# Softmax floats written in one piece each and the loop over key groups written out, in a cross-attention kernel

## The chip, the cores and the metric

The kernel runs on one core of a Trainium2 chip. The metric is the device time of one execution in microseconds (us). The profile is that of one further execution on the same kind of chip, whose span runs from the first to the last instruction of the program.

## The reference

Two blocks with a residual each: a cross-attention with 32 query heads over 8 key/value heads, and a feed-forward of 64 low-rank experts of which 16 are taken per token. All arithmetic is float32. What the change touches is the attention:

```python
x = x + xattn(layernorm(x), ctx, ...)          # (2, 512, 1024)
#   kv = concat([context, latents])            # 1024 + 512 keys
#   q, k, v = projections; q, k = rms_norm(...)
#   scores = einsum("bhgqd,bhkd->bhgqk", qg, k) / sqrt(128)
#   probs  = softmax(scores)
#   out    = einsum("bhgqk,bhkd->bhgqd", probs, v) @ Wo
x = x + experts(layernorm(x), ...)
```

## The kernel before

Float32 precision is had from TensorE by halves: each operand is split into a high part and a low rest, and a product is three matmuls, high by high, high by low, low by high (split_matmul, lines 51 to 53). The program has three stages, one behind the other: the projections, which leave keys, values and queries in DRAM; the attention; and the experts. The change lies in the attention (lines 706 to 1171).

The attention handles 8 key groups (KVH), in each 2 batches by 4 query heads, so 64 heads in all. A head has 512 queries, in 4 tiles of 128, and 1536 keys, in 3 chunks of 512. One query tile against all keys is called a top; there are 4 per head, 32 per group and 256 in all. Every engine runs one program of slots, 96 in a group (BODY): a slot holds one score chunk, one tile of the value product (V) and, in five of six slots, a part of the output projection (3, 3, 2, 2 and 2 matmuls, PARTS). So a top takes three slots. Each engine does in slot s the work of a step that lies some slots back (the LAG constants), so consecutive tops overlap as in a pipeline.

The way of top t:

- TensorE writes its three score chunks into the score buffer ps_s[t % 2], three matmuls each. There are two such buffers, so top t+2 takes that of top t. The order of the chunks is 0, 1, 2; only in the last top of every fourth head (one top in 16) is it 1, 2, 0 (chunks).
- VectorE takes the maximum of each chunk (largest, L1126), and the negated maximum over the three (nm, L1155).
- ScalarE takes the exponential of all 1536 columns in place with their sum (L1077) and scales the sum (L1080); VectorE takes the reciprocal (ri, L1136).
- ScalarE writes the high half of the probabilities as 16-bit floats into p16 (L1087): chunk 0, then chunks 1 and 2. VectorE writes the low half, the scaled value less the high half, as 16-bit floats (low, L1118), with the same two parts.
- SyncE turns each half with a transposing DMA from p16 into pt16 (turn, L890), GpSimd makes float32 of a tile at a time (L933, L935), and TensorE multiplies it by the values (ps_o).

In a slot with both, VectorE runs this order for top t and the next one, called ahead (t+1):

```python
largest(k, ahead, 0)
reciprocal of t                    # waits for the scaled sum
largest(k, ahead, 1)
low(k, t, slice(0, 1))             # waits for the high half's first part
largest(k, ahead, 2); nm of ahead
low(k, t, slice(1, NCH))           # waits for the high half's rest
```

TensorE waits ahead of every score chunk of top t for the low half of top t - 2, counted in two steps a top: `pe.wait_ge(s_lo, tops(k, t - 2, 2) - (1 if c == 0 else 0))`. Chunk 0 needs the first part only, chunks 1 and 2 need both.

The groups are run as run(0), a hardware loop over groups 1 to 7, and run(8), which only finishes what is still open. Each engine has its own such loop.

Of the kernel before, what the change touches and what calls it, by code (L numbers as in the profile page):

```python
# [21 lines left out]
ACT = mybir.ActivationFunctionType  # L22
ALU = mybir.AluOpType
# [10 lines left out]
KVH = 8  # L34
# [4 lines left out]
CW = 512  # L39
# [666 lines left out]
def attention(nc, stores, loads, wo, x, wr_t, acc, ident, p16, stage, hgw, norm, s_wr):  # L706
# [30 lines left out]
    with ExitStack() as ctx:  # L737
# [139 lines left out]
        @block.sync  # L877
        def _(sp):
            sp.sem_inc(s_wst, 32 * GRP)
            for r in range(2):  # L880
                sp.sem_inc(s_thi[r], 8 * TOPS)
                sp.sem_inc(s_tlo[r], 8 * TOPS)

            def turn(k, t, half, ready, done):

                n, i = t // QT, t % QT
                sp.wait_ge((s_chi, s_clo)[half], tiles(k, (n - 2) * KT + KT - 1))
                sp.sem_inc(s_carry, 1)
                sp.wait_ge(ready, tops(k, t, 2))
                sp.sem_inc(s_carry, 1)  # L890
                sp.dma_start(pt16[:, n % 2, half * KT:(half + 1) * KT, i * P:(i + 1) * P],
                             p16[:, t % 2, half, :], transpose=True).then_inc(done[t % 2], 16)

            def run(k):
                for s in slots(k):
                    t = at(k, s, LAG_THI, NCH)
                    if t is not None:
                        turn(k, t, 0, s_hi, s_thi)
                    t = at(k, s, LAG_TLO, NCH)
                    if t is not None:  # L900
                        turn(k, t, 1, s_lo, s_tlo)

            stores_done(sp)
            sp.dma_start(acc[:, :, :], x.rearrange("(t p) d -> p t d", p=P)).then_inc(s_acc, 16)
            run(0)
            with sp.Fori(1, KVH) as k:
                run(k)
            run(KVH)
            sp.wait_ge(s_clo, tiles(KVH, -1))
            sp.dma_start(hgw[:, 0, :].rearrange("p (j n) -> p j n", j=DC),  # L910
                         wr_t.rearrange("(j p) n -> p j n", p=P)).then_inc(s_wr, 16)

        @block.gpsimd
        def _(pool):
            pool.sem_inc(s_wlo, 2 * GRP)
            pool.sem_inc(s_whi, 2 * GRP)
            pool.sem_inc(s_chi, BODY)
            pool.sem_inc(s_clo, BODY)
            pool.sem_inc(s_olo, HB)
            stores_done(pool)  # L920

            def run(k):
                for s in slots(k):
                    y = s - LAG_C
                    if exists(k, y):
                        n, j = y // KT, y % KT
                        if j == 0:
                            for t in range(n * QT + QT - 2, n * QT + QT):
                                pool.wait_ge(s_thi[t % 2], turned(k, t))
                                pool.wait_ge(s_tlo[t % 2], turned(k, t))  # L930
                        pool.wait_ge(s_pv, tiles(k, y - 2))
                        pool.sem_inc(s_carry, 1)
                        nc.gpsimd.tensor_scalar(pt_hi[:, y % 2, :], pt16[:, n % 2, j, :], 1.0, 1.0,  # L933
                                                ALU.mult, ALU.mult).then_inc(s_chi, 1)
                        nc.gpsimd.tensor_scalar(pt_lo[:, y % 2, :], pt16[:, n % 2, KT + j, :], 1.0, 1.0,  # L935
                                                ALU.mult, ALU.mult).then_inc(s_clo, 1)
                    n = at(k, s, LAG_OLO)
                    if n is not None:
                        b, h = n % HB // GRP, n % GRP
                        pool.wait_ge(s_ohi, heads(k, n))  # L940
                        nc.gpsimd.tensor_tensor(o_lo[:, b, h, :], oraw, o_hi(b, h).bitcast(F32),
                                                ALU.subtract).then_inc(s_olo, 1)
                    if w_piece(k, s):
                        back, i = w_piece(k, s)
                        half, h = divmod(i, GRP)
                        cols = slice(half * WHALF, (half + 1) * WHALF)
                        pool.wait_ge(s_wst, k * (32 * GRP) + 32 * GRP * (1 - back) + 16 * (i + 1))
                        pool.wait_ge(s_wo, units(k, (N_WO + GRP - 1 if half == 0 else NB * N_WO - 1)
                                                 - (back + 1) * NB * N_WO))
                        pool.sem_inc(s_carry, 1)  # L950
                        nc.gpsimd.tensor_scalar(wo_hi[:, h, cols], w_raw, 1.0, 1.0, ALU.mult, ALU.mult)\
                            .then_inc(s_whi, 1)
                        pool.wait_ge(s_whi, splits(k, i - back * 2 * GRP))
                        nc.gpsimd.tensor_tensor(wo_lo[:, h, cols], w_raw, wo_hi[:, h, cols].bitcast(F32),
                                                ALU.subtract).then_inc(s_wlo, 1)

            run(0)
            with pool.Fori(1, KVH) as k:
                run(k)
            run(KVH)  # L960

        @block.tensor
        def _(pe):
# [5 lines left out]
            def run(k):  # L969
                for s in slots(k):  # L970
                    y = s - LAG_S
                    if exists(k, y):
                        n, e = y // KT, y % KT
                        i, t = e // NCH, y // NCH
                        c = chunks(n, i)[e % NCH]
                        b, r = n % HB // GRP, n % 2
                        if e == 0:
                            pe.wait_ge(loads.s_q[r], k * (16 * HB) + 32 * (n // 2 + 1))
                        if i == 0 and n % GRP == 0:
                            pe.wait_ge(loads.s_k[c], k * (32 * NB) + 32 * (n // GRP + 1))  # L980
                        pe.wait_ge(s_lo, tops(k, t - 2, 2) - (1 if c == 0 else 0))
                        ks, qs = k_hi[:, loads.key_place(b, c), :], slice(i * P, (i + 1) * P)
                        split_matmul(nc, ps_s[:, t % 2, c, :], q_hi[:, r, qs], q_lo[:, r, qs],
                                     ks, k_lo[:, loads.key_place(b, c), :], True, True).then_inc(s_score, 1)
# [34 lines left out]
                        norm.spread_tensor(pe, SPREAD_AT[s], stage, ps_s[:, 0, 0:2, :])  # L1019

            run(0)
            with pe.Fori(1, KVH) as k:
                run(k)
            run(KVH)

        @block.scalar
        def _(act):
            act.sem_inc(s_exp, TOPS)
            act.sem_inc(s_rs, TOPS)
            act.sem_inc(s_hi, 2 * TOPS)  # L1030
            act.sem_inc(s_oraw, HB)
            act.sem_inc(s_ohi, HB)
            stores_done(act)
# [31 lines left out]
            def run(k):  # L1065
                for s in slots(k):
# [16 lines left out]
                    if t is not None:  # L1083
                        act.wait_ge(s_ri, tops(k, t))
                        act.wait_ge(s_thi[t % 2], turned(k, t - 2))
                        for part in (slice(0, 1), slice(1, NCH)):
                            nc.scalar.activation(p16[:, t % 2, 0, part.start * CW:part.stop * CW],  # L1087
                                                 ps_s[:, t % 2, part, :].rearrange("p c q -> p (c q)"), ACT.Copy,
                                                 scale=ri[:, t % 2:t % 2 + 1]).then_inc(s_hi, 1)
                    n = at(k, s, LAG_O)  # L1090
                    if n is not None:
                        b, h = n % HB // GRP, n % GRP
# [8 lines left out]
                        norm.spread_scalar(act, SPREAD_AT[s], ps_s[:, 0, 0:2, :])  # L1101

            run(0)
            with act.Fori(1, KVH) as k:
                run(k)
            run(KVH)

        @block.vector
        def _(dve):
            dve.sem_inc(s_max, NCH * TOPS)  # L1110
            dve.sem_inc(s_nm, TOPS)
            dve.sem_inc(s_ri, TOPS)
            dve.sem_inc(s_lo, 2 * TOPS)
            dve.sem_inc(s_add, NB * N_WO)
            stores_done(dve)

            def low(k, t, part):
                nc.vector.scalar_tensor_tensor(  # L1118
                    p16[:, t % 2, 1, part.start * CW:part.stop * CW],
                    ps_s[:, t % 2, part, :].rearrange("p c q -> p (c q)"), ri[:, t % 2:t % 2 + 1],  # L1120
                    p16[:, t % 2, 0, part.start * CW:part.stop * CW], ALU.mult, ALU.subtract).then_inc(s_lo, 1)

            def largest(k, t, i):

# [4 lines left out]
            def run(k):  # L1129
                for s in slots(k):  # L1130
# [5 lines left out]
                        nc.vector.reciprocal(ri[:, t % 2:t % 2 + 1], rs[:, t % 2, 1:2]).then_inc(s_ri, 1)  # L1136
                    if ahead is not None:
                        largest(k, ahead, 1)
                    if t is not None:
                        dve.wait_ge(s_hi, tops(k, t, 2) - 1)  # L1140
                        dve.wait_ge(s_tlo[t % 2], turned(k, t - 2))
                        low(k, t, slice(0, 1))
                    if wo_part(k, s):
                        v, b, u, c = wo_part(k, s)
                        if c == len(PARTS) - 1:
# [9 lines left out]
                        nc.vector.tensor_reduce(nm[:, ahead % 2:ahead % 2 + 1], mx[:, ahead % 2, :], AX.X, ALU.max,  # L1155
                                                negate=True).then_inc(s_nm, 1)
                    if t is not None:
                        dve.wait_ge(s_hi, tops(k, t, 2))
                        low(k, t, slice(1, NCH))
                    if last_units(k) and s in NORM_AT:  # L1160
                        if NORM_AT[s] == 0:
                            dve.wait_ge(s_clo, tiles(k, -1))
# [3 lines left out]
                        norm.spread_vector(dve, SPREAD_AT[s], ps_s[:, 0, 0:2, :])  # L1166

            run(0)
            with dve.Fori(1, KVH) as k:
                run(k)  # L1170
            run(KVH)


def experts(nc, a_t, b_r, acc, ident, stage, hgw, arena_b, norm, s_wr, out):
# [333 lines left out]
```

## Time and profile before

| | |
|---|---|
| median of 3 runs | 2735.35 us (2731.33 to 2740.53) |
| time of the profiled execution | 2727.74 us |
| its span | 2725.9 us, 1.8 us less than its time |
| mean granted TensorE clock | 0.986 |
| TensorE matmuls busy | 2609.6 us |
| VectorE, ScalarE, GpSimd busy | 1623.4, 1211.1, 1522.0 us |

The attention stage runs from about 970 to 2475 us of the span. Matmuls of 512 columns show as about 0.39 us each in the profile but overlap: one starts about 0.23 us behind the other. A row of a group of instructions gives busy time, mean duration of one, then the engine's idle time just before them with what ended it. DMAs are not counted as busy time of an engine.

### The profile page before, as it was taken

Reading aid. Unit: us, or ns where it says so; the run is one execution under the profiler, and the core shown is the slowest. Engines: PE = TensorE matmul, PEld = TensorE weight load, DVE = VectorE, ACT = ScalarE, POOL = GpSimd, SP = SyncE. Lnnn points to the kernel's source line nnn. Section 1 sums busy time; section 2 is a strip of 40 time slices with the busy share of each in tenths; the row PEclk is TensorE's granted clock in tenths of the full one; section 3 lists DMA queues with packets and bytes.
Section 4 is the critical chain, followed back from the end, with each engine's and each line's share of the span. In section 5 each row is a group of like instructions: output and inputs, shape, how many; then the busy total and the mean of one; then the engine's idle time right before and its main releaser. Section 6 shows DMA issues by size and latency. Waiting matters only on the chain. (4 is left out here: it accounts for less than half of the span.)

```text
span 2725.9 us, 41177 instructions
## 1 busy us (share of the span) xinstructions
PE 2609.6 (96%) x11392; PEld 2098.1 (77%) x11392; DVE 1623.4 (60%) x2785; ACT 1211.1 (44%) x1896; POOL 1522.0 (56%) x1872
## 2 busy tenths in 40 slices
PE   7999999899999978999999999999999999997999
PEld 5888888688888856787778777877877777775777
DVE  6421244542124467787777777777877777773642
ACT  3211122221112256666666666666666666661210
POOL 5110555521055417868778778677786787782511
PEclk9999999999999989999999999999999999998999
DMA  6443555544355679999999999999998999990411
GB/s 208 137 133 95 163 177 176 186 148 132 93 160 170 210 184 211 214 197 223 193 204 215 204 198 207 200 221 199 198 224 190 206 212 201 209 178 21 142 51 39
DMA packets 1084548, 472.16 MB, mean 173 GB/s; under 512 B 817088, under 2 KB 1005504, under 8 KB 1084352
## 3 DMA queue, kind: packets, MB, share of 16 engines
q1 hardware_dynamic: 859808, 285.55, 50.6%
q10 hardware_dynamic: 224544, 184.60, 22.1%
q14 instruction: 146, 1.20, 0.1%
q8 instruction: 50, 0.82, 0.1%
HBM read 180.62 MB, written 88.08 MB: 99 GB/s over the span
## 5 line engine op out<-in xcount | busy, mean ns | idle before, releaser
L933 POOL TENSOR_SCALAR arena_a<-pt 128x512 fp32r<-128x512 f16 x768 | 476.5, 620 | 411.2 <-PE ps_o L53 307.4
L1126 DVE TENSOR_REDUCE mx<-ps_s 128x1 f32<-128x512 f32 x768 | 526.8, 688 | 265.0 <-PE ps_s L53 244.8
L1118 DVE SCALAR_TENSOR_TENSOR rows<-ps_s,ri,rows 128x512 f16<-128x512 f32 (+1 forms) x512 | 519.5, 1015 | 46.9 <-ACT rows L1087 33.9
L1077 ACT ACTIVATE ps_s<-ps_s,nm 128x1536 f32<-128x1536 f32 x256 | 387.9, 1515 | 331.9 <-DVE nm L1155 331.9
L1087 ACT ACTIVATE rows<-ps_s,ri 128x512 f16<-128x512 f32 (+1 forms) x512 | 433.1, 898 | 132.5 <-DVE ri L1136 132.5
L935 POOL TENSOR_SCALAR arena_b<-pt 128x512 fp32r<-128x512 f16 x768 | 476.5, 620 | 0.0
L217 POOL TENSOR_SCALAR w_hi<-stage_a 128x2048 fp32r<-128x2048 f32 x46 | 90.1, 1959 | 561.5 <-PE ps_u L53 522.5
L51 PE MATMUL ps_s<-arena_a,arena_b 128*128 128x512 f32 x768 | 312.5, 407 | 31.4 <-DVE rows L1118 25.4
L51 PE MATMUL ps_o<-arena_a 128*128 128x512 f32 x768 | 306.6, 399 | 27.1 <-POOL arena_b L935 27.0
L51 PE MATMUL ps_u<-w_hi,kvx_hi 128*128 128x512 f32 x768 | 306.6, 399 | 2.8 <-DVE e_lo L513 2.8
L53 PE MATMUL ps_s<-arena_a,arena_b 128*128 128x512 f32 x768 | 305.8, 398 | 0.0
L52 PE MATMUL ps_o<-arena_b,arena_a 128*128 128x512 f32 x768 | 304.6, 397 | 0.0
L52 PE MATMUL ps_s<-arena_a,arena_b 128*128 128x512 f32 x768 | 304.1, 396 | 0.0
L53 PE MATMUL ps_o<-arena_a 128*128 128x512 f32 x768 | 303.7, 396 | 0.0
L53 PE MATMUL ps_u<-w_hi,kvx_lo 128*128 128x512 f32 x768 | 300.2, 391 | 0.0
L52 PE MATMUL ps_u<-w_lo,kvx_hi 128*128 128x512 f32 x768 | 299.3, 390 | 0.0
L474 DVE TENSOR_REDUCE ss<-sq 128x4 f32<-128x512 f32 x112 | 76.8, 686 | 347.8 <-ACT sq L366 347.8
L366 ACT ACTIVATE sq<-ps_u 128x512 f32<-128x512 f32 x112 | 67.1, 599 | 387.0 <-PE ps_u L53 386.7
L1002 PE MATMUL ps_m<-wo_hi,arena_b 128*128 128x512 f32 x624 | 226.6, 396 | 0.5 <-DVE acc L1150 0.5
L51 PE MATMUL ps_u<-w_hi,arena_a 128*128 128x512 f32 x512 | 204.4, 399 | 18.5 <-DVE arena_b L465 12.9
L51 PEld LDWEIGHTS ps_s<-arena_a,arena_b 128*128 128x128 f32 x768 | 146.0, 190 | 95.9 <-DVE rows L1118 56.2
L219 POOL TENSOR_TENSOR w_lo<-stage_a,w_hi 128x2048 fp32r<-128x2048 f32 x46 | 212.0, 4608 | 3.8
(146 smaller groups left out, 4426.2 us busy)
## 6 DMA issues: line engine op xcount, KB each, us to landing
stage_a<-in_w_kvq SPq DMA_DIRECT2D x48, 1024.0 KB, 5.7
q_hi_s<-e_hi ACTq DMA_DIRECT2D x64, 256.0 KB, 2.4
q_lo_s<-e_lo ACTq DMA_DIRECT2D x64, 256.0 KB, 2.8
w_raw<-in_wo ACTq DMA_DIRECT2D x64, 256.0 KB, 4.0
arena_b<-q_hi_s ACTq DMA_DIRECT2D x62, 256.0 KB, 3.2
arena_b<-q_lo_s ACTq DMA_DIRECT2D x62, 256.0 KB, 3.5
k_hi_s<-e_hi ACTq DMA_DIRECT2D x48, 256.0 KB, 2.4
k_lo_s<-e_lo ACTq DMA_DIRECT2D x48, 256.0 KB, 2.8
```

What stands on the lines that cost most here:

```text
L51: nc.tensor.matmul(out, w_hi, x_hi, start=start, stop=False)
L52: nc.tensor.matmul(out, w_hi, x_lo, start=False, stop=False)
L53: return nc.tensor.matmul(out, w_lo, x_hi, start=False, stop=stop)
L217: nc.gpsimd.tensor_scalar(hi, raw, 1.0, 1.0, ALU.mult, ALU.mult).then_inc(s_hi, 1)
L219: nc.gpsimd.tensor_tensor(lo, raw, hi.bitcast(F32), ALU.subtract).then_inc(s_lo, 1)
L933: nc.gpsimd.tensor_scalar(pt_hi[:, y % 2, :], pt16[:, n % 2, j, :], 1.0, 1.0, ALU.mult, ALU.mult).then_inc(s_chi, 1)
L935: nc.gpsimd.tensor_scalar(pt_lo[:, y % 2, :], pt16[:, n % 2, KT + j, :], 1.0, 1.0, ALU.mult, ALU.mult).then_inc(s_clo, 1)
L1002: last = nc.tensor.matmul(wo_bank(k, b, u), o_half[:, qs], w_half[:, h, ws], start=z == 0, stop=z == 3 * GRP - 1)
L1077: nc.scalar.activation(whole, whole, ACT.Exp, bias=nm[:, t % 2:t % 2 + 1], accum_out=rs[:, t % 2, 0:1]).then_inc(s_exp, 1)
L1087: nc.scalar.activation(p16[:, t % 2, 0, part.start * CW:part.stop * CW], ps_s[:, t % 2, part, :].rearrange("p c q -> p (c q)"), ACT.Copy, ...
L1118: nc.vector.scalar_tensor_tensor(p16[:, t % 2, 1, part.start * CW:part.stop * CW], ps_s[:, t % 2, part, :].rearrange("p c q -> p (c q)"), ...
L1126: nc.vector.reduce_max(mx[:, t % 2, i:i + 1], ps_s[:, t % 2, chunks(t // QT, t % QT)[i], :], AX.X)\
```

## The change

The high half of a top is written by one ScalarE instruction of 1536 columns, and the low half by one VectorE instruction of 1536 columns, which stands at the end of VectorE's slot, behind the third maximum and the negated maximum of the next top. The semaphores s_hi and s_lo count one step a top in place of two, and TensorE waits ahead of every score chunk of top t for the whole low half of top t - 2. The transposing DMAs wait for a whole half, as before. On all five engines the hardware loop over groups 1 to 7 is a Python loop, so that the program holds the groups one after the other.

```diff
                 sp.sem_inc(s_carry, 1)
-                sp.wait_ge(ready, tops(k, t, 2))
+                sp.wait_ge(ready, tops(k, t))
                 sp.sem_inc(s_carry, 1)
...
             run(0)
-            with sp.Fori(1, KVH) as k:
+            for k in range(1, KVH + 1):
                 run(k)
-            run(KVH)
             sp.wait_ge(s_clo, tiles(KVH, -1))
...
             run(0)
-            with pool.Fori(1, KVH) as k:
+            for k in range(1, KVH + 1):
                 run(k)
-            run(KVH)
 
...
                             pe.wait_ge(loads.s_k[c], k * (32 * NB) + 32 * (n // GRP + 1))
-                        pe.wait_ge(s_lo, tops(k, t - 2, 2) - (1 if c == 0 else 0))
+                        pe.wait_ge(s_lo, tops(k, t - 2))
                         ks, qs = k_hi[:, loads.key_place(b, c), :], slice(i * P, (i + 1) * P)
...
             run(0)
-            with pe.Fori(1, KVH) as k:
+            for k in range(1, KVH + 1):
                 run(k)
-            run(KVH)
 
...
             act.sem_inc(s_rs, TOPS)
-            act.sem_inc(s_hi, 2 * TOPS)
+            act.sem_inc(s_hi, TOPS)
             act.sem_inc(s_oraw, HB)
...
                         act.wait_ge(s_thi[t % 2], turned(k, t - 2))
-                        for part in (slice(0, 1), slice(1, NCH)):
-                            nc.scalar.activation(p16[:, t % 2, 0, part.start * CW:part.stop * CW],
-                                                 ps_s[:, t % 2, part, :].rearrange("p c q -> p (c q)"), ACT.Copy,
-                                                 scale=ri[:, t % 2:t % 2 + 1]).then_inc(s_hi, 1)
+                        nc.scalar.activation(p16[:, t % 2, 0, :], ps_s[:, t % 2, :, :].rearrange("p c q -> p (c q)"),
+                                             ACT.Copy, scale=ri[:, t % 2:t % 2 + 1]).then_inc(s_hi, 1)
                     n = at(k, s, LAG_O)
...
             run(0)
-            with act.Fori(1, KVH) as k:
+            for k in range(1, KVH + 1):
                 run(k)
-            run(KVH)
 
...
             dve.sem_inc(s_ri, TOPS)
-            dve.sem_inc(s_lo, 2 * TOPS)
+            dve.sem_inc(s_lo, TOPS)
             dve.sem_inc(s_add, NB * N_WO)
...
 
-            def low(k, t, part):
+            def low(k, t):
                 nc.vector.scalar_tensor_tensor(
-                    p16[:, t % 2, 1, part.start * CW:part.stop * CW],
-                    ps_s[:, t % 2, part, :].rearrange("p c q -> p (c q)"), ri[:, t % 2:t % 2 + 1],
-                    p16[:, t % 2, 0, part.start * CW:part.stop * CW], ALU.mult, ALU.subtract).then_inc(s_lo, 1)
+                    p16[:, t % 2, 1, :], ps_s[:, t % 2, :, :].rearrange("p c q -> p (c q)"), ri[:, t % 2:t % 2 + 1],
+                    p16[:, t % 2, 0, :], ALU.mult, ALU.subtract).then_inc(s_lo, 1)
 
...
                         largest(k, ahead, 1)
-                    if t is not None:
-                        dve.wait_ge(s_hi, tops(k, t, 2) - 1)
-                        dve.wait_ge(s_tlo[t % 2], turned(k, t - 2))
-                        low(k, t, slice(0, 1))
                     if wo_part(k, s):
...
                     if t is not None:
-                        dve.wait_ge(s_hi, tops(k, t, 2))
-                        low(k, t, slice(1, NCH))
+                        dve.wait_ge(s_hi, tops(k, t))
+                        dve.wait_ge(s_tlo[t % 2], turned(k, t - 2))
+                        low(k, t)
                     if last_units(k) and s in NORM_AT:
...
             run(0)
-            with dve.Fori(1, KVH) as k:
+            for k in range(1, KVH + 1):
                 run(k)
-            run(KVH)
 
```

## Rows read from the trace of the kernel before

**Rows 1.** The page: busy us (share of the span) xinstructions of each engine.

```profile
PE 2609.6 (96%) x11392; PEld 2098.1 (77%) x11392; DVE 1623.4 (60%) x2785; ACT 1211.1 (44%) x1896; POOL 1522.0 (56%) x1872
```

**Rows 2.** Stretches: us, then busy us of each engine, granted clock, DMA share, GB/s.

```profile
960.00:1108.00 148.00, 117.62 (x440) 84.67 (x439) 104.41 (x181) 90.49 (x135) 77.33 (x121) 0.92 0.92 209
...
1200.00:1250.00 50.00, 48.97 (x211) 39.36 (x210) 38.23 (x66) 32.22 (x48) 35.43 (x56) 1.00 0.98 194
...
1550.00:1600.00 50.00, 50.00 (x217) 40.37 (x216) 40.33 (x69) 33.18 (x49) 34.89 (x56) 1.00 0.92 195
```

**Rows 3.** Waits of TensorE, 1120 to 2450 us: us in total, times, longest.

```profile
PE ps_s L51 <- DVE rows L1118: 15.4, 15, 1.0
PE ps_o L51 <- POOL arena_b L935: 13.1, 7, 2.2
```

**Rows 4.** Timeline at a reversed top: start, duration, instruction [idle before <- releaser].

```profile
1236.05 0.39 PE L53 MATMUL ps_s<-arena_a,arena_b 128*128 128x512 f32 x1
...
1236.48 0.69 DVE L1126 TENSOR_REDUCE mx<-ps_s 128x1 f32<-128x512 f32 x1 [0.48 <-PE ps_s L53]
...
1237.21 0.16 DVE L1155 TENSOR_REDUCE nm<-mx 128x1 f32<-128x3 f32 x1
...
1237.30 1.28 DVE L1118 SCALAR_TENSOR_TENSOR rows<-ps_s,ri,rows 128x1024 f16<-128x1024 f32 x1
1237.40 1.51 ACT L1077 ACTIVATE ps_s<-ps_s,nm 128x1536 f32<-128x1536 f32 x1 [0.73 <-DVE nm L1155]
...
1238.64 0.50 PE L51 MATMUL ps_s<-arena_a,arena_b 128*128 128x512 f32 x1 [1.03 <-DVE rows L1118]
...
1238.98 0.39 PE L52 MATMUL ps_s<-arena_a,arena_b 128*128 128x512 f32 x1
```

**Rows 5.** Groups by form, VectorE and ScalarE: busy us, mean ns | idle before.

```profile
L1118 DVE SCALAR_TENSOR_TENSOR rows<-ps_s,ri,rows 128x1024 f16<-128x1024 f32 x256 | 328.4, 1283 | 8.7 <-issue 8.4 <-ACT rows L1087 0.3
L1118 DVE SCALAR_TENSOR_TENSOR rows<-ps_s,ri,rows 128x512 f16<-128x512 f32 x256 | 191.1, 747 | 38.3 <-ACT rows L1087 33.6 <-DMA pt<-rows 4.4
...
L1136 DVE RECIPROCAL ri<-rs 128x1 f32<-128x1 f32 x256 | 40.6, 159 | 10.0 <-ACT rs L1080 2.1
...
L1087 ACT ACTIVATE rows<-ps_s,ri 128x1024 f16<-128x1024 f32 x256 | 284.1, 1110 | 0.0
L1087 ACT ACTIVATE rows<-ps_s,ri 128x512 f16<-128x512 f32 x256 | 175.6, 686 | 132.5 <-DVE ri L1136 132.5
```

**Rows 6.** Timeline, TensorE: first score matmul of tops 1, 25, 27 and 256.

```profile
979.23 0.77 PE L51 MATMUL ps_s<-arena_a,arena_b 128*128 128x512 f32 x1 [4.28 <-DMA q_lo_s<-e_lo]
...
1108.16 0.40 PE L51 MATMUL ps_s<-arena_a,arena_b 128*128 128x512 f32 x1
...
1119.23 0.40 PE L51 MATMUL ps_s<-arena_a,arena_b 128*128 128x512 f32 x1
...
2436.20 0.50 PE L51 MATMUL ps_s<-arena_a,arena_b 128*128 128x512 f32 x1 [1.00 <-DVE rows L1118]
```

**Rows 7.** Loop edges: VectorE's waits, one edge's timeline, two stretches with an edge.

```profile
DVE mx L1126 <- issue: 17.9, 6, 3.0
...
1316.61 0.50 PE L51 MATMUL ps_o<-arena_a 128*128 128x512 f32 x1 [2.18 <-POOL arena_b L935]
...
1500.00:1550.00 50.00, 47.34 (x196) 37.75 (x197) 37.67 (x64) 31.94 (x46) 35.46 (x56) 0.97 0.90 194
...
1850.00:1900.00 50.00, 46.84 (x199) 36.66 (x198) 37.42 (x63) 31.37 (x47) 38.13 (x59) 1.00 0.92 194
```

**Rows 8.** Two stalls of the first tops, and the stretches behind them.

```profile
1077.48 0.47 PE L51 MATMUL ps_o<-arena_a 128*128 128x512 f32 x1 [1.61 <-POOL arena_b L935]
...
1077.40:1081.00 3.60, 3.52 (x15) 2.74 (x15) 1.83 (x4) 1.69 (x3) 3.49 (x5) 1.00 1.21 252
...
1098.90 0.47 PE L51 MATMUL ps_o<-arena_a 128*128 128x512 f32 x1 [1.77 <-POOL arena_b L935]
...
1098.90:1103.00 4.10, 4.10 (x11) 3.25 (x12) 1.60 (x3) 1.23 (x2) 3.67 (x6) 0.58 1.17 313
```

## The prediction

> **What bounds the kernel now.** I read four views, the coarse one first. The page's busy times [rows 1] say that TensorE is the bound: busy for 96% of the span, VectorE for 60%, ScalarE for 44%. All edits lie in the attention stage, so I looked at stretches of it next [rows 2]. In a settled stretch TensorE is busy for all 50.00 us at the full granted clock (2.4 GHz), VectorE for 40.33, the DMA engines for 0.92 of the time; in the first 148 us TensorE is busy for 118 and the granted clock is 0.92. So in the settled part every microsecond in which TensorE stands still is added to the time, and nothing that another engine saves takes any away.
>
> The list of TensorE's waits over the settled part [rows 3] shows what it loses: 15.4 us in 15 waits for L1118, the instruction that makes the low half, and 13.1 us in 7 waits for GpSimd. Both kinds matter here. The first kind is rare because it comes at one top in sixteen only, and the timeline shows why [rows 4]. At that top the key chunks are taken in the order 1, 2, 0, so its first scores need not the first chunk of the low half but the rest of it, and that is computed behind the next top's third maximum. The reader is to follow the chain there: the third score matmul of the top ahead starts at 1236.05; its maximum runs at 1236.48, the maximum over three chunks at 1237.21, the low part of 1024 columns from 1237.30 for 1.28 us; the waiting score matmul starts at 1238.64. That is **2.59 us** from the start of the one matmul to that of the other, and TensorE had work for only some of it: it sat idle for 1.03.
>
> **Part 1, the low half in one instruction.** L1118 now runs twice a top, 747 ns for 512 columns early in the slot and 1283 ns for 1024 at its end [rows 5]. The step from one width to the other is 536 ns, so 1536 columns should take 1283 + 536 = 1.82 us, which is 0.21 us less than 747 + 1283. No row shows this width on VectorE; the bounds are 1.28 (the wide one as it is) and 2.03 (the two as they are), and I take the straight line through both rows. The saving lies beside a TensorE that is full, and is worth nothing in the settled part.
>
> What counts is where it stands. Top t+2 is written into the score buffer of top t, and its first score matmul waits for all of low(t), at all three chunks, where before it waited for the early 512 columns alone. Low(t) now stands in VectorE's queue behind the third maximum of top t+1, which needs the last score matmul of top t+1. So what the reversed top shows happens at **every** top, with an instruction 0.54 us longer: from the third score matmul of one top to the first of the next 2.59 + 0.54 = 3.13 us. On TensorE the matmuls of the value product, the output projection and the scores are queued behind that wait; nothing can pass it.
>
> From that first matmul to the third matmul of the last chunk TensorE has 18 matmuls where the output projection gives 3 to the two slots between, or 19 where it gives 4 (its five parts go 3, 3, 2, 2, 2 over six slots, the sixth has none, and two tops take six slots). Two tops take 11.07 us now, 1108.16 to 1119.23 [rows 6], for 48 matmuls, 0.2306 each. The matmul after a wait takes 0.34 [rows 4]. So the two kinds of cycle are 3.13 + 0.34 + 16 x 0.2306 = 7.16 and 3.13 + 0.34 + 17 x 0.2306 = 7.39: **14.54 us for two tops in place of 11.07**.
>
> The score matmuls of the 25th top start at 1108.16 and those of the last at 2436.20 [rows 6]: 231 cycles, 1328.0 us now. After: 231 x 7.27 = 1679.4, that is **+351 us**. The 1328.0 hold the old waits and the loop edges, so Part 3 has no term of its own.
>
> **The first 24 tops** have no output projection between them, the first six no value product either. They take 1108.16 - 979.23 = 128.9 us now [rows 6]. With the value product a cycle has 15 matmuls: 3.13 + 0.34 + 13 x 0.2306 = 6.46, times 18 = 116. Without it, it has 9, and 3.13 + 0.34 + 7 x 0.2306 = 5.08; but there the high half is late (Part 2) by some 0.3, and at the half clock, which this stretch already has in part [rows 2], more: I take 6.0, times 6 = 36. For the clock in the other 18, 10 us more. Together 162, so **+33 us**; bounds +18 (full clock throughout) and +57 (half clock after most stalls).
>
> **Part 2, the high half in one instruction.** Two of 686 and 1110 ns become one of 1110 + 424 = 1.53 us [rows 5]; 0.26 us less for ScalarE, busy for 44%. It delays the early low part only, which is gone. Is it in time for the whole one? Count from the third score matmul of top t: the exponential starts 1.35 later and takes 1.51 [rows 4], the sum is read and scaled by 3.3. The reciprocal stands behind the first maximum of top t+1, whose scores end late now: 3.13 + 0.57, then 0.43 + 0.69 for the maximum, so 4.8, with the reciprocal 5.0 (159 ns [rows 5]), the high half at 6.6. Low(t) can start at 7.16 + 1.25 = 8.4. The cover is 1.8 us; a ScalarE copy of the finished head ahead of it (0.60 in length) eats a part once in four tops. I cost it at nothing; without cover, by 0.5 us at one top in four, it would be 32 us.
>
> SyncE's transposes waited for both parts of each half already; that queue keeps its order, and the transfers get more time per top, so the value product's waits for GpSimd in the first tops should go. After the low half GpSimd still has four slots before the value product needs it.
>
> **Part 3, the loop written out.** At each of six loop edges the trace shows VectorE idle for 3.0 us with no releaser but issue, and TensorE for 2.18 behind GpSimd [rows 7]. Behind four of the six the 50 us around have a mean granted clock of 0.97, behind the other two 1.00: 0.03 of 50 us is 3 us at half the clock (1.2 GHz), where half the work is done, so 1.5 us lost. With the slow matmul behind a wait that is about 2.5 us six times and 1.5 us four times: 21 us, contained above. It goes if straight code is fetched ahead of its use; the first of nine rounds is straight code already, and no row of its settled part has such a stop.
>
> The Trainium skill, Runtime: NRT & Kernel Launch, section Instruction fetch mechanics, says that a taken branch breaks the sequential prefetch and stalls the engine, and that full unrolling is preferred for it; the six edges agree, with 3.0 us each on VectorE.
>
> A second rule speaks against the other half of the change. The Trainium skill, Perfetto Trace Analysis, section Optimizing Scalar/DVE Operations, says that grouping into larger operations helps where the engine is saturated, and that where it is not but makes bubbles on others, breaking instructions up lets work finish sooner. By its first half the sum would be 0.21 us gained at up to 256 tops, 54 us, by its second half a loss; VectorE's 40 of 50 us beside a full TensorE put this kernel under the second.
>
> **Sum.** 2727.7 (the profiled execution) + 351 + 33 = 3112 us. The median of the runs shown is 7.6 us above the profiled execution, so **3120**.
>
> **Rivals.**
> *The clock falls at the new stalls* (0.20). TensorE will sit idle 1.03 + 0.54 = 1.57 us at every second top and 1.34 at the others. In rows, the stall of 1.03 us at 1238.64 left the clock full [rows 2]; one of 1.61 at 1077.48 did too; the one of 1.77 at 1098.90 was followed by the half clock, and so were four of the six at the edges [rows 7, 8]. Of these 1.57 is nearest to the 1.61 that left it full, but not far from those that did not. If it falls at half of the 116 longer stalls, 58 x 1.5 = 87 us more, about 3205; at all of them 174, 3295.
>
> *Not slower: the wait stays hidden and the edges decide* (0.03). That needs more than 3.13 us of TensorE work between the third matmul of top t+1 and the first of t+2; it has five or six matmuls, 1.2 to 1.4 us. It decides only where the two score buffers let TensorE be a top ahead, which the wait at t-2 forbids. Then the old 15 waits (1.3 each, 20 us) and the edges (21) would go: 2735 - 41 = 2694.
>
> *VectorE's saving decides* (0.01). Were VectorE the bound, 0.21 us at each of 256 tops: 2735 - 54 = 2681. Only the first tops look so.
>
> *The written-out code is fetched late* (0.05). If each seam between rounds stops as an edge does, 6 x 2.5 = 15 us more: 3135. *The high half is late*, worked out above (0.05): 3152.
>
> My forecast has 0.66. The range 3080 to 3230 takes in its own bounds (0.1 us a cycle either way is 23 us, the early tops 18 to 57), the last two rivals and the milder half of the clock's. What a measurement can tell from no change is about 0.3%, 8 us: faster by more 0.03, within it 0.01, slower 0.96.
>
> **What would show it.** One wide instruction of about 1.82 us on L1118's successor, 256 of them; nearly 256 waits of TensorE's score matmuls for it, 1.3 to 1.6 us each, some 370 us in all; two tops in 14.5 us; TensorE's busy share down to some 84%; no issue stops of 2 us at round seams; the granted clock near full past the first tops. Wrong it would be if the clock shows 0.8 there, or if the low half starts ahead of the third maximum.

## The result

The changed kernel takes 3122.86 us (median of 4 runs, 3115.11 to 3123.84) against 2733.34 us before (4 runs): a ratio of 1.1421, 95% interval 1.1395 to 1.1447. That is 389.5 us more, and 3 us from the forecast of 3120.

The page of the changed kernel, busy time by engine, answers to [rows 1]:

```profile
PE 2657.2 (85%) x11392; PEld 2089.7 (67%) x11392; DVE 1597.9 (51%) x2529; ACT 1171.4 (38%) x1640; POOL 1521.2 (49%) x1872
```

TensorE runs the same 11392 matmuls, but is busy for 85% of the span. VectorE and ScalarE have 256 instructions fewer each and are less busy than before. No engine is full now: they wait for one another, and the rows below show in what order.

Stretches of the changed kernel (us, busy us of each engine, granted clock, DMA share, GB/s) answer to [rows 2]: the first tops, a settled stretch, and the whole settled part.

```profile
993.00:1155.00 162.00, 110.56 (x381) 81.69 (x381) 94.95 (x142) 84.58 (x104) 78.73 (x122) 0.88 0.81 179
1550.00:1600.00 50.00, 39.62 (x166) 30.27 (x165) 30.63 (x46) 25.10 (x32) 32.73 (x50) 1.00 0.79 170
...
1143.50:2870.00 1726.50, 1379.47 (x5705) 1053.18 (x5703) 1020.96 (x1530) 854.46 (x1061) 1046.95 (x1619) 1.00 0.77 160
```

In the settled part TensorE works 39.6 of 50 us where it worked 50.00, and the granted clock is 1.00 over 1726 us: in this execution the new stalls do not bring the half clock.

The waits of TensorE from 1156 to 2834 us (total, times, longest) answer to [rows 3]. One row is the whole answer:

```profile
PE ps_s L51 <- DVE rows L1112: 338.3, 231, 1.9
```

231 tops, 231 waits for the one instruction that makes the low half, 1.46 us each in the mean. The waits for GpSimd are gone. The timeline of one cycle of the changed kernel answers to [rows 4]; the reader is to start at the matmul of 1427.97, the third score matmul of a top's last chunk:

```profile
1425.74 1.54 ACT L1083 ACTIVATE rows<-ps_s,ri 128x1536 f16<-128x1536 f32 x1 [1.69 <-DVE ri L1129]
...
1427.97 0.39 PE L53 MATMUL ps_s<-arena_a,arena_b 128*128 128x512 f32 x1
...
1428.40 0.69 DVE L1119 TENSOR_REDUCE mx<-ps_s 128x1 f32<-128x512 f32 x1 [1.39 <-PE ps_s L53]
...
1429.12 0.16 DVE L1144 TENSOR_REDUCE nm<-mx 128x1 f32<-128x3 f32 x1
1429.20 1.82 DVE L1112 SCALAR_TENSOR_TENSOR rows<-ps_s,ri,rows 128x1536 f16<-128x1536 f32 x1
...
1431.07 0.50 PE L51 MATMUL ps_s<-arena_a,arena_b 128*128 128x512 f32 x1 [1.33 <-DVE rows L1112]
```

It is the chain of the reversed top of before, now at every top and with a longer last link: 3.10 us from 1427.97 to 1431.07, where [rows 4] had 2.59. VectorE itself waited 1.39 us for the scores: each engine waits for the other in turn. The high half ended at 1427.28, 1.9 us before the low half began, so ScalarE is not in the ring.

Groups by form of the changed kernel answer to [rows 5]:

```profile
L1112 DVE SCALAR_TENSOR_TENSOR rows<-ps_s,ri,rows 128x1536 f16<-128x1536 f32 x256 | 465.3, 1818 | 2.4 <-ACT rows L1083 1.8 <-issue 0.5
...
L1083 ACT ACTIVATE rows<-ps_s,ri 128x1536 f16<-128x1536 f32 x256 | 394.1, 1540 | 332.2 <-DVE ri L1129 332.2
```

The joined instructions are cheaper than their parts, 1818 ns for 747 + 1283 and 1540 for 686 + 1110. Last, the first score matmuls of tops 1, 7, 25, 27 and 256 of the changed kernel, as in [rows 6]:

```profile
992.96 0.77 PE L51 MATMUL ps_s<-arena_a,arena_b 128*128 128x512 f32 x1 [4.28 <-DMA q_lo_s<-e_lo]
...
1029.86 0.50 PE L51 MATMUL ps_s<-arena_a,arena_b 128*128 128x512 f32 x1 [2.71 <-DVE rows L1112]
...
1155.27 0.47 PE L51 MATMUL ps_s<-arena_a,arena_b 128*128 128x512 f32 x1 [1.42 <-DVE rows L1112]
...
1169.72 0.50 PE L51 MATMUL ps_s<-arena_a,arena_b 128*128 128x512 f32 x1 [1.33 <-DVE rows L1112]
...
2833.12 0.50 PE L51 MATMUL ps_s<-arena_a,arena_b 128*128 128x512 f32 x1 [1.54 <-DVE rows L1112]
```

From these rows the 395.1 us between the two spans divide as follows: 231 settled cycles 1677.85 for 1328.04, +349.8; the first 24 tops 162.3 for 128.9, +33.4; the start of the attention, 992.96 for 979.23, +13.7, in a stage that was not touched; what follows the last top, -1.8.

### The profile page after: what moved, and what is told of

Read it like the earlier page. It is cut to its first block and busy times, and to the rows that moved or that the text cites. A ratio compares the mean times of both kernels' runs of the same rounds, so it can differ in the third digit from the quotient of the medians.

```text
span 3121.0 us, 35877 instructions
## 1 busy us (share of the span) xinstructions
PE 2657.2 (85%) x11392; PEld 2089.7 (67%) x11392; DVE 1597.9 (51%) x2529; ACT 1171.4 (38%) x1640; POOL 1521.2 (49%) x1872
## 5 line engine op out<-in xcount | busy, mean ns | idle before, releaser
L51 PE MATMUL ps_s<-arena_a,arena_b 128*128 128x512 f32 x768 | 332.1, 432 | 394.3 <-DVE rows L1112 390.0
L1083 ACT ACTIVATE rows<-ps_s,ri 128x1536 f16<-128x1536 f32 x256 | 394.1, 1540 | 332.2 <-DVE ri L1129 332.2
L1112 DVE SCALAR_TENSOR_TENSOR rows<-ps_s,ri,rows 128x1536 f16<-128x1536 f32 x256 | 465.3, 1818 | 2.4 <-ACT rows L1083 1.8
L53 PE MATMUL ps_s<-arena_a,arena_b 128*128 128x512 f32 x768 | 306.7, 399 | 0.0
L52 PE MATMUL ps_s<-arena_a,arena_b 128*128 128x512 f32 x768 | 306.4, 399 | 0.0
```

Source lines behind the costliest of these rows:

```text
L51: nc.tensor.matmul(out, w_hi, x_hi, start=start, stop=False)
L52: nc.tensor.matmul(out, w_hi, x_lo, start=False, stop=False)
L53: return nc.tensor.matmul(out, w_lo, x_hi, start=False, stop=stop)
L1083: nc.scalar.activation(p16[:, t % 2, 0, :], ps_s[:, t % 2, :, :].rearrange("p c q -> p (c q)"), ACT.Copy, scale=ri[:, t % 2:t % 2 + 1]).th ...
L1112: nc.vector.scalar_tensor_tensor(p16[:, t % 2, 1, :], ps_s[:, t % 2, :, :].rearrange("p c q -> p (c q)"), ri[:, t % 2:t % 2 + 1], p16[:, t ...
```

## The experiments

Two things were changed at once, and the low half in two ways: it is joined, and it is late. The theory was that TensorE's wait is the stretch from the last score matmul to the end of the first piece of the low half that the next score matmul needs, so that place and width both cost; the rivals were that one alone does, and, for the loop, that its edges matter or do not.

**1. The loop alone.** The kernel before, its five loops written out.

```diff
-            with pe.Fori(1, KVH) as k:
+            for k in range(1, KVH + 1):
                 run(k)
-            run(KVH)
```

> The kernel before with its loops over groups written out, nothing else. Theory (the edges stop the engines, straight code does not): the six stops go, 21 us less, about 2712. Rival (written-out code is fetched late, each seam stops as an edge did): no change, 2733. Rival (the 13.7 us by which the projections of the changed kernel are longer come from the longer program): 2726, and its first score matmul starts near 993 us in place of 979.

2715.61 us (6 runs) for 2733.25 (11 runs), a ratio of 0.9927, interval 0.9912 to 0.9942: faster by 0.7%. First score matmuls of tops 25 and 256 of this kernel:

```profile
1123.83 0.40 PE L51 MATMUL ps_s<-arena_a,arena_b 128*128 128x512 f32 x1
...
2429.49 0.50 PE L51 MATMUL ps_s<-arena_a,arena_b 128*128 128x512 f32 x1 [0.99 <-DVE rows L1114]
```

The 231 cycles take 1305.7 us for 1328.0, so 22.3 us less. Counted from first score matmul to first score matmul, the six cycles that hold an edge were longer in the kernel before by 2.4 us where the clock stayed full behind the edge (two) and by 3.6 to 4.0 where it fell (four), 20.3 us in all for the 21 counted. The other 2 us are the balance of differences both ways; a wait of 2.6 us for keys in this kernel, for instance, has no counterpart in the kernel before. The projections were long in this execution too, which run 8 takes up.

**2. The loop put back under the change.** The changed kernel with the hardware loops of before.

```diff
-            for k in range(1, KVH + 1):
+            with pe.Fori(1, KVH) as k:
                 run(k)
+            run(KVH)
```

> The changed kernel with its hardware loops back. Theory (an edge stops VectorE, which now stands on the path between two tops): 2.5 us at each of six edges, 15 more than the changed kernel, about 3138, up to 3147 if the clock falls behind some. Rival (the edge is hidden in the stall that is there anyway): 3123.

3115.48 us (4 runs), ratio 1.1398, interval 1.1381 to 1.1414; the changed kernel's interval overlaps it. The theory fell. Tops 25 and 256, then TensorE's waits and VectorE's from 1146 to 2826 us of this kernel:

```profile
1145.21 0.47 PE L51 MATMUL ps_s<-arena_a,arena_b 128*128 128x512 f32 x1 [1.42 <-DVE rows L1116]
...
2825.97 0.50 PE L51 MATMUL ps_s<-arena_a,arena_b 128*128 128x512 f32 x1 [1.54 <-DVE rows L1116]
...
PE ps_s L51 <- DVE rows L1116: 338.3, 231, 1.7
PE ps_s L51 <- DMA arena_a<-k_lo_s: 1.4, 1, 1.4
...
DVE mx L1123 <- PE ps_s L53: 665.5, 693, 2.9
DVE rows L1116 <- issue: 2.1, 7, 0.3
```

1680.8 us for 1677.9, with the same 338.3 us of waits. Of the 2.9 us between them 1.75 lie in one cycle with a wait for keys, and the changed kernel itself takes 1680.8 in run 9. The six cycles that hold an edge are longer than in the changed kernel by 0.2 us each, about 1 us in all, against 20 under a full TensorE. VectorE's six stops of 3.0 us with no releaser but issue [rows 7] are not in its list any more; it waits 665.5 us for scores here, which leaves room for the branches.

**3. The low half joined, but ahead of the third maximum.**

```diff
                         largest(k, ahead, 1)
+                    if t is not None:
+                        dve.wait_ge(s_hi, tops(k, t))
+                        dve.wait_ge(s_tlo[t % 2], turned(k, t - 2))
+                        low(k, t)
...
-                    if t is not None:
-                        dve.wait_ge(s_hi, tops(k, t))
-                        dve.wait_ge(s_tlo[t % 2], turned(k, t - 2))
-                        low(k, t)
```

> The changed kernel with the one wide low half moved ahead of the next top's third maximum. Theory (the place costs most, but the wide pieces lie on a chain of their own): TensorE's wait behind the third maximum goes; the chain low half 1.73, maximum 0.72, negated maximum 0.19, exponential and sum 1.86, reciprocal 0.30, high half 1.54, start of the low half 0.12 gives 6.46 us a top in place of 7.26, so 231 x 0.80 = 185 less, about 2938; with ScalarE's copies of finished heads in it up to 2970. Rival (place alone): back to the time of the loop written out alone, 2712 to 2733. Rival (width alone): no change, 3123.

2898.73 us (4 runs), ratio 1.0605, interval 1.0590 to 1.0621. Neither rival; the theory was 39 us too high. VectorE's queue in this kernel, from one low half to the next, then the exponential and the high half on ScalarE in the same stretch:

```profile
1478.86 1.82 DVE L1112 SCALAR_TENSOR_TENSOR rows<-ps_s,ri,rows 128x1536 f16<-128x1536 f32 x1 [1.02 <-ACT rows L1083]
1480.59 0.68 DVE L1119 TENSOR_REDUCE mx<-ps_s 128x1 f32<-128x512 f32 x1
1481.30 0.16 DVE L1148 TENSOR_REDUCE nm<-mx 128x1 f32<-128x3 f32 x1
...
1483.40 0.16 DVE L1129 RECIPROCAL ri<-rs 128x1 f32<-128x1 f32 x1 [0.97 <-ACT rs L1077]
...
1485.32 1.82 DVE L1112 SCALAR_TENSOR_TENSOR rows<-ps_s,ri,rows 128x1536 f16<-128x1536 f32 x1 [1.04 <-ACT rows L1083]
...
1481.50 1.51 ACT L1074 ACTIVATE ps_s<-ps_s,nm 128x1536 f32<-128x1536 f32 x1 [2.68 <-DVE nm L1148]
...
1483.75 1.53 ACT L1083 ACTIVATE rows<-ps_s,ri 128x1536 f16<-128x1536 f32 x1
```

The low half waits for the high half now, the high half for the reciprocal, that for the exponential of this top, and the exponential for a negated maximum that stands behind the previous low half: a ring through VectorE and ScalarE, 6.46 us in this instance, 6.35 in the mean over 231 tops (1467.7 us). The shorter mean cycle (25 us) and shorter first tops (150.1 for the 162.3 of the changed kernel) make up 37 of the 39 us.

**4. Late, but in two pieces.**

```diff
-                        low(k, t)
+                        low(k, t, slice(0, 1))
+                        low(k, t, slice(1, NCH))
...
-                        pe.wait_ge(s_lo, tops(k, t - 2))
+                        pe.wait_ge(s_lo, tops(k, t - 2, 2) - (1 if c == 0 else 0))
```

> The changed kernel with the low half in two instructions again, of 512 and 1024 columns, both behind the third maximum, each counted, chunk 0 of the scores waiting for the first alone. Theory (TensorE waits for what stands between the last score matmul and the first piece that it needs): 3.13 - 1.07 = 2.06 us from matmul to matmul, two tops in 12.4 us in place of 14.5, 231 x 1.06 = 245 and some 25 in the first tops less, about 2853. Rival (the joining does not matter, the place does all): no change or, with one more fixed cost of 0.2 us a top, 3123 to 3172.

2862.09 us (4 runs), ratio 1.0479, interval 1.0462 to 1.0496: 261 us faster than the change with one more VectorE instruction a top. TensorE's first score matmuls of three tops in a row in this kernel, the last a reversed one:

```profile
1449.12 0.50 PE L51 MATMUL ps_s<-arena_a,arena_b 128*128 128x512 f32 x1 [0.83 <-DVE rows L1112]
1455.20 0.50 PE L51 MATMUL ps_s<-arena_a,arena_b 128*128 128x512 f32 x1 [0.26 <-DVE rows L1112]
1462.69 0.50 PE L51 MATMUL ps_s<-arena_a,arena_b 128*128 128x512 f32 x1 [1.67 <-DVE rows L1112]
```

A common cycle is 6.08 here, a reversed one 7.49, since chunk 1 needs the second piece too. The expectation left those 15 out: 15 x 1.3 = 20 us, which is all that the settled part (1452.3 for 1433 expected) had over it.

**5. The high half joined alone.** As 1, with ScalarE's two instructions as one; the low half as before, its early piece waiting for the whole high half.

```diff
-                        for part in (slice(0, 1), slice(1, NCH)):
...
+                        nc.scalar.activation(p16[:, t % 2, 0, :], ps_s[:, t % 2, :, :].rearrange("p c q -> p (c q)"),
+                                             ACT.Copy, scale=ri[:, t % 2:t % 2 + 1]).then_inc(s_hi, 1)
```

> The kernel before with its loops written out and the high half in one instruction; the low half in two, in its old places. Theory (the high half joined is covered): the early low piece starts 0.85 us later, and the chain early low piece 0.67, maximum 0.72, negated maximum 0.19, exponential and sum 1.86, reciprocal 0.30, high half 1.54, start 0.12 gives 5.4 us a top, just under TensorE's 5.53; with the copies of finished heads about 5.55: 0 to 10 us more than the loops written out alone, 2712 to 2722. Rival (joining the high half alone already binds): 0.3 us or more at each of 231 tops, 2780 or more.

2728.11 us (12 runs) for 2731.28 (18 runs), ratio 0.9984, interval 0.9969 to 0.9999. Against 0.9927 for the loop alone that is 0.6%, some 15 us, uncertain by about 6: probably more than the 0 to 10 of the theory, and far less than the rival's. The 231 cycles of the two profiles differ by as much (1321.3 and 1305.7). TensorE's listed waits are only some 5 us longer, 27.5 us for 22.3; where the rest goes was not settled.

**6. The stalls of the kernel before taken away.** As 1; where the top after next is a reversed one, the halves are made with chunk 1 early, then 2 and 0.

```diff
+        def parts(t):
+            first = chunks((t + 2) // QT, (t + 2) % QT)[0]
+            return [slice(0, 1), slice(1, NCH)] if first == 0 else [slice(1, 2), slice(2, 3), slice(0, 1)]
...
-                        pe.wait_ge(s_lo, tops(k, t - 2, 2) - (1 if c == 0 else 0))
+                        pe.wait_ge(s_lo, tops(k, t - 2, 2) - (1 if c == chunks(n, i)[0] else 0))
```

> The kernel before with its loops written out, and in the one top of 16 whose score buffer goes to a top with chunks in the order 1, 2, 0 the halves are made in that order too: chunk 1 early, chunks 2 and 0 late, in two instructions. Theory: the 15 waits of 1.03 us, 1.3 with the slow start, go: about 20 us less than the loops written out alone, 2692. Rival (these waits have another cause, such as the keys that are loaded then): no less than the loops written out alone.

2716.38 us (7 runs), ratio 0.9941, interval 0.9920 to 0.9962: no less than the loop alone. The waits did have the cause assumed and did go, but the time did not. In the profile 13 of the 15 cycles into a reversed top are 1.16 us shorter than in kernel 1, and a few others are longer, two of them by 3.9 and 7.1 us, so that the 231 cycles take 1307.5 us for 1305.7. TensorE's waits from 1120 to 2440 us in kernel 1:

```profile
PE ps_s L51 <- DVE rows L1114: 18.4, 17, 3.2
PE ps_s L51 <- DMA arena_a<-k_lo_s: 2.6, 1, 2.6
PE ps_o L51 <- POOL arena_b L934: 1.3, 3, 0.6
```

and in kernel 6, over the same stretch:

```profile
PE ps_o L51 <- POOL arena_b L938: 11.8, 9, 4.7
PE ps_s L51 <- DMA arena_a<-k_lo_s: 5.3, 8, 2.1
PE ps_s L51 <- DVE rows L1120: 3.2, 2, 2.2
```

15 us of waits for the low half became 13 us of waits for GpSimd and for keys. Behind GpSimd stand the transposing DMAs. GpSimd's waits from 1120 to 2440 us, kernel 6:

```profile
POOL arena_a L936 <- DMA pt<-rows: 22.4, 12, 5.0
```

where kernel 1 has 11.0 us in 7 waits and the kernel before 3.2 in 2. With the DMA engines busy for 0.92 of a settled stretch and more [rows 2], they may be the next limit. Whether they lack rate, or start late for want of buffers or because the halves of a reversed top are now finished later, was not tried.

**7. The high half in two again, under the change.**

```diff
-                        nc.scalar.activation(p16[:, t % 2, 0, :], ps_s[:, t % 2, :, :].rearrange("p c q -> p (c q)"),
-                                             ACT.Copy, scale=ri[:, t % 2:t % 2 + 1]).then_inc(s_hi, 1)
+                        for part in (slice(0, 1), slice(1, NCH)):
...
```

> The changed kernel with the high half in two instructions again; the low half joined and late as changed. Theory (the high half has 1.8 us of cover here): TensorE's cycle stays 14.5 us for two tops, 3123 within 8 us. Rival (the longer high half delays the low one): 13 us or more less, as the joined high half cost in the split kernel.

3119.45 us (4 runs), ratio 1.1430, interval 1.1397 to 1.1464; 231 cycles in 1677.6 us. The joined high half costs nothing here: its cover is real.

**8 and 9. Both kernels once more**, unchanged, for one profile each.

> The kernel before once more, unchanged, for the start of its attention. If the length of the projections belongs to the kernel, the first score matmul starts at 979 us again; if it varies from execution to execution, it may start as late as 993.

> The changed kernel once more, unchanged, for the start of its attention. If the length of the projections belongs to the program, the first score matmul starts at 993 us again; if it varies from execution to execution, it may start as early as 979. Its 231 settled cycles take 1678 us either way.

One execution each, 2741.88 and 3117.98 us. The first score matmul of the kernel before in run 8:

```profile
991.18 0.77 PE L51 MATMUL ps_s<-arena_a,arena_b 128*128 128x512 f32 x1 [4.28 <-DMA q_lo_s<-e_lo]
```

and of the changed kernel in run 9:

```profile
985.34 0.76 PE L51 MATMUL ps_s<-arena_a,arena_b 128*128 128x512 f32 x1 [4.28 <-DMA q_lo_s<-e_lo]
```

So the kernel before, too, can start its attention 12 us later than in its first profile, and the changed one 8 us earlier: the length of the projections varies from execution to execution, and the 13.7 us are not the change's. The settled cycles took 1328.8 and 1680.8 us, within 3 us of the first profiles. Those 3 us of run 9 hold something that the first profile does not show. At one top TensorE waits 1.90 us in both executions, the longest of the settled waits. First the 50 us around it in the first profile of the changed kernel, where it ends at 1932.61; then, in run 9, the matmul that ends the stall, a later one, and the stretch in which that lies:

```profile
1900.00:1950.00 50.00, 39.31 (x164) 29.98 (x163) 30.50 (x46) 24.73 (x32) 27.48 (x44) 1.00 0.74 152
...
1925.93 0.50 PE L51 MATMUL ps_s<-arena_a,arena_b 128*128 128x512 f32 x1 [1.90 <-DVE rows L1112]
...
1927.86 0.63 PE L52 MATMUL ps_s<-arena_a,arena_b 128*128 128x512 f32 x1
...
1927.40:1930.80 3.40, 3.40 (x9) 2.64 (x8) 0.98 (x3) 1.54 (x1) 1.20 (x2) 0.50 0.62 117
```

The same stall left the clock full in the one execution and was followed by the half clock in the other, which made that cycle 1.6 us longer. Of all kernels run, the loop written out alone has the lowest ratio, 0.9927; run 6, at 0.9941, can't be told from it.

## Why the prediction came out

**The wait at every top** was the mechanism, and its size came out: 3.10 us from matmul to matmul for 3.13, 14.45 us for two tops (1155.27 to 1169.72) for 14.54, 349.8 us for 351 over 231 cycles. What made this possible is that the kernel before already held the case at one top in sixteen, [rows 4], and only one link had to be stretched, by 1818 - 1283 = 535 ns for 536.

**The first 24 tops**: 33.4 us for 33, and both parts of it: 36.9 us for 36 over the first six, 125.4 for 126 over the other 18. The granted clock there was 0.88. Among the 18, six tops hold a stretch of half clock; one of them took 7.3 us and five about 8.0, where most others took 6.4 to 6.5, so the allowance of 10 us for the clock was needed.

**Place and width.** The prediction did not part them; the runs do. Four kernels have the high half joined and the loop written out, so that they differ in the low half alone. Their 231 cycles take 1321.3 us with two pieces and the first one early (run 5), 1452.3 with two pieces and both late (run 4), 1467.7 joined and early (run 3) and 1677.9 joined and late (the change). So the place alone costs 131 us, the joining alone 146, and both together 357, more than the sum. That bears out the Trainium skill, Perfetto Trace Analysis, section Optimizing Scalar/DVE Operations: on an engine that is not saturated but makes bubbles on another, smaller pieces may let work finish sooner. With both pieces late VectorE spends more time on two than on one, and the kernel is 261 us faster (run 4).

**The high half** at nothing: right (run 7), with 1.9 us of cover for 1.8 estimated. Where the low half is not late it costs some 15 us (run 5).

**The clock** stayed full behind the stalls, 229 of them of 1.3 to 1.55 us, so the rival that had most of the remaining chance did not come. The margin is small: the one stall of 1.90 us was followed by the half clock in run 9.

**What failed** are two prices of rivals. "If each seam between rounds stops as an edge does, 6 x 2.5 = 15 us more" took the price of a stop from a full TensorE; in the changed kernel real edges cost about 1 us (run 2). And in the "not slower" rival the 15 old waits were worth 20 us; taken away, they gave nothing (run 6), as waits for the transposes and the keys came in their place. By run 6 that rival would have ended near 2716, not 2694.

**The last 7.6 us of the sum**, put in for the median, happened to fit. The attention accounts for 383.2 of the 389.5 us between the medians; the rest is of the size by which the projections vary, and the 3 us between forecast and median say nothing on the argument.

## What to carry to other kernels

Before two instructions are joined, look at who waits for the first of them: the joined one releases at its end, and if it stands behind work that needs the waiting engine's own last result, two engines that overlapped take turns. Look in the trace for a rare place where the new order already occurs, and price the change from that. And a stop or a saving is worth what the limiting engine makes of it in that kernel: the same six loop edges cost 20 us under a full TensorE and about 1 under one that waits.

## What was not expected of the hardware

The projections, the same code in each kernel, took 979 to 993 us in these profiles. Some VectorE instructions in them run long: L477, which works on 4 columns, took 171 ns in the median and up to 4158 ns in the profile of the kernel before. Its 112 instances sum to 56.1 to 57.6 us in the three traces whose attention starts at 979 to 982 us and to 59.0 to 60.6 in the five where it starts at 991 to 993, so they hold some 3 of the 12 us. In the first profile of the changed kernel one that took 3.83 us ran beside a 4.88 us subtraction on GpSimd, and in the kernel before the one at the same place took 1.17 us. That the two engines hold each other up there is what the timeline suggests; it was not tried by itself.
